# A graph network on one core: two query tiles ahead instead of three, MLP weights sent inside the attention block, result rows turned by halves

## The edit

Three things are joined. First, tile 2's `square`, `bare_rows`, `root`, `normalise` and `store` move from before the units into units 1 to 6, tile 0 is turned before query 2 is made, and tile 2 is turned after unit 5 instead of unit 1. Second, the MLP's weights are laid into the room of `mixer_W` (the projection's weights) and their transfers are issued in the attention block once the tenth projection has been made; the next block no longer issues them. Third, PE waits for one half's `finish` ahead of row tiles 0 to 4 and for the other's ahead of tiles 5 to 9, where it waited for both ahead of tile 0.

```diff
 def last_rows(nc, k, mlp, route, load_more):
             with nc.allow_non_contiguous_dma(reason="one bias value per partition"):
-                mlp.load(sp)
                 route.load(sp)
...
 class Mlp:
+        self.loaded = k.lasting_sem(f"{name}_loaded")
+        first, second = chunks * hidden, self.outs * D
+        self.A = room[:, 0:first].rearrange("p (c f) -> p c f", c=chunks)
+        self.B = room[:, first:first + second].rearrange("p (c d) -> p c d", c=self.outs)
+        self.bb = room[0:PT, first + second:first + second + D]
+        self.ba = room[:, first + second + D:first + second + D + self.outs]
...
-        sp.dma_start(self.A[:], chunks_of(w1)).then_inc(self.loaded, 16)
-        sp.dma_start(self.ba[:], b1.rearrange("(k p) -> p k", p=128)).then_inc(self.loaded, 16)
-        sp.dma_start(self.B[:], chunks_of(w2)).then_inc(self.loaded, 16)
+        sp.dma_start(self.A, chunks_of(w1)).then_inc(self.loaded, 16)
+        sp.dma_start(self.B, chunks_of(w2)).then_inc(self.loaded, 16)
+        sp.dma_start(self.ba, b1.rearrange("(k p) -> p k", p=128)).then_inc(self.loaded, 16)
         send(sp, self.bb, spread(b2, D), self.loaded)
...
 def attention, block.sync:
                 g2.load_arms(sp, 0)
+                sp.wait_ge(projected, NT)
+                with nc.allow_non_contiguous_dma(reason="one bias value per partition"):
+                    mlp.load(sp)
 block.tensor:
                 query(1, 1)
+                turn(0)
                 query(2, 0)
                 query(2, 1)
-                turn(0)
...
                         unit(h, t)
-                        if u in (0, 1):
-                            turn(1 + u)
+                        if u in (0, 5):
+                            turn(1 + u // 5)
...
                     if t == 0:
-                        pe.wait_ge(tidy, 2 * parts)
                         pe.wait_ge(added, NT)
+                    if t % nt == 0:
+                        pe.wait_ge(tidy, 2 * (t // nt + 1))
 block.scalar:
                 root(1)
-                square(2)
-                root(2)
...
-                        if u in (2, 3):
-                            store(u - 1)
+                        if u == 1:
+                            square(2)
+                        if u == 2:
+                            store(1)
+                        if u == 3:
+                            root(2)
+                        if u == 6:
+                            store(2)
 block.vector:
                 dve.wait_ge(turned, 1)
-                bare_rows(2)
-                normalise(2)
...
+                        if u == 1:
+                            bare_rows(2)
+                        if u == 3:
+                            normalise(2)
...
 def program:
-        with nc.sbuf_tensor("GT", [128, 2, N], F32) as GT:
+        with nc.sbuf_tensor("GT", [128, 2, N], F32) as GT, nc.sbuf_tensor("mixer_W", [128, KD, D], F32) as W:
+            mlp = Mlp(k, "gmlp", ..., GT, 2, HID, W[:].rearrange("p c d -> p (c d)"))
```

More of the change, by code:

```diff
@@ L1146, with __init__, open @@
 class Mlp:
[L1149 to L1153, removed]
-        self.outs = hidden // 128
-        self.A, self.B = sb("w1", [128, chunks, hidden]), sb("w2", [128, self.outs, D])
-        self.ba, self.bb, self.G = sb("b1", [128, self.outs]), sb("b2", [PT, D]), sb("h", [128, self.outs, N])
+    def __init__(self, k, name, w1, b1, func, w2, b2, src, chunks, hidden, room):
+        self.k, self.name, self.weights, self.func, self.src, self.chunks = k, name, (w1, b1, w2, b2), func, src, chunks
+        self.loaded = k.lasting_sem(f"{name}_loaded")
+        self.outs = hidden // 128
+        first, second = chunks * hidden, self.outs * D
[3 more added lines that the diff above has]
+        self.ba = room[:, first + second + D:first + second + D + self.outs]
+    def open(self, nc, ctx):
+        self.made, self.stored, self.out, self.added, self.rested = (
+            self.k.sem(f"{self.name}_{s}") for s in ("hidden", "stored", "out", "added", "rested"))
+        self.G = ctx.enter_context(nc.sbuf_tensor(f"{self.name}_h", [128, self.outs, N], F32))
     def load(self, sp):
         w1, b1, w2, b2 = self.weights
-        sp.dma_start(self.A[:], chunks_of(w1)).then_inc(self.loaded, 16)
-        sp.dma_start(self.ba[:], b1.rearrange("(k p) -> p k", p=128)).then_inc(self.loaded, 16)
-        sp.dma_start(self.B[:], chunks_of(w2)).then_inc(self.loaded, 16)
+        sp.dma_start(self.A, chunks_of(w1)).then_inc(self.loaded, 16)
+        sp.dma_start(self.B, chunks_of(w2)).then_inc(self.loaded, 16)
+        sp.dma_start(self.ba, b1.rearrange("(k p) -> p k", p=128)).then_inc(self.loaded, 16)
         send(sp, self.bb, spread(b2, D), self.loaded)
@@ L1205, in vector @@
             for i in range(NT):
-                dve.tensor_tensor(k.X[:, i, :], k.X[:, i, :], self.bb[:], ALU.add).then_inc(self.rested, 1)
+                dve.tensor_tensor(k.X[:, i, :], k.X[:, i, :], self.bb, ALU.add).then_inc(self.rested, 1)
         dve.wait_ge(self.out, t + 1)
@@ L2174, in weigh, with attention @@
                                  op1=ALU.mult).then_inc(self.weights, 1)
-def attention(nc, k, a, hx, AS8, RUN, W, kvS, W2, GT):
+def attention(nc, k, a, hx, AS8, RUN, W, kvS, W2, GT, mlp):
     heads, width = HEADS1, HID // HEADS1
@@ L2662, in program @@
             experts_layer(nc, k, "moe0", EXP0, 2, a["L0_ffn_b_fc"], a["L0_ffn_w_proj"], a["L0_ffn_b_proj"], W1, w1_loaded, None)
-        with nc.sbuf_tensor("GT", [128, 2, N], F32) as GT:
+        with nc.sbuf_tensor("GT", [128, 2, N], F32) as GT, nc.sbuf_tensor("mixer_W", [128, KD, D], F32) as W:
+            mlp = Mlp(k, "gmlp", a["L1_gnn_Wm1"], a["L1_gnn_bm1"], ACT.Relu, a["L1_gnn_Wm2"], a["L1_gnn_bm2"],
+                      GT, 2, HID, W[:].rearrange("p c d -> p (c d)"))
             with ExitStack() as c1:
@@ L2668, in program @@
                 hx, AS8 = tile("hx", [PT, NT, HEADS1, HID // HEADS1 + 1]), tile("AS8", [PT, NT, 2 * HEADS1])
-                RUN, W = tile("RUN", [128, HEADS1, N]), tile("mixer_W", [128, KD, D])
+                RUN = tile("RUN", [128, HEADS1, N])
                 kvS, W2 = tile("kvS", [PT, D]), tile("gat2_W", [128, 2, HID + 2])
                 front(nc, k, a, hx, AS8, RUN, W, kvS, W2, GT)
-                attention(nc, k, a, hx, AS8, RUN, W, kvS, W2, GT)
+                attention(nc, k, a, hx, AS8, RUN, W, kvS, W2, GT, mlp)
             k.recycle()
             with ExitStack() as c1:
-                mlp = Mlp(nc, k, "gmlp", a["L1_gnn_Wm1"], a["L1_gnn_bm1"], ACT.Relu, a["L1_gnn_Wm2"], a["L1_gnn_bm2"],
-                          GT, 2, HID, c1)
+                mlp.open(nc, c1)
                 route = RowRouter(nc, k, "moe1_rt", a["L1_ffn_Wg"], a["L1_ffn_bg"], EXP1, 1, False, c1)
```

## The program it belongs to

```python
h = jax.nn.relu(gat_conv(x, src, dst, W1, a_src1, a_dst1, b1, HEADS))   # 4 heads of 64
h = jax.nn.relu(gat_conv(h, src, dst, W2, a_src2, a_dst2, b2, 1))       # 1 head of 256
h = jax.nn.relu(h @ Wm1 + bm1)
gnn = h @ Wm2 + bm2

phi_q = _l2norm(q)
attn = phi_q * kv[:, None, :]
mix = _layernorm(attn, ln_out_g, ln_out_b) @ w_proj

x = x + gnn + mix
x = x + ffn(_layernorm(x))      # one of 4 experts for each node
```

## The kernel as it stood

| | before |
| --- | --- |
| time, median of 3 (lowest to highest) | 1826.43 us (1825.70 to 1826.88) |
| time of the profiled execution | 1824.7 us |
| span of the profiled execution | 1822.5 us |
| mean granted clock of PE, share of full speed | 0.942 |
| PE busy | 1596.5 us (88%) |
| DVE busy | 945.9 us (52%) |
| ACT busy | 662.5 us (36%) |
| GpSimd busy | 359.8 us (20%) |

### Profiler output for the unedited kernel

One profiled execution on the slowest core, in us unless ns is written; L12 is line 12 of the kernel. 1 busy time (PEld: TensorE's weight loads), 2 busy tenths in 40 slices (PEclk: granted clock), 3 DMA queues, 4 the chain that ended last, 5 costly groups with the idle time before them and its releaser, 6 DMA issues. The chain is left out here.

```text
span 1822.5 us, 18890 instructions
## 1 busy us (share of the span) xinstructions
PE 1596.5 (88%) x6298; PEld 972.4 (53%) x6299; DVE 945.9 (52%) x1881; ACT 662.5 (36%) x1251; POOL 359.8 (20%) x308
## 2 busy tenths in 40 slices
PE   6979999599899998599998699996888899976798
PEld 4545565456565554366664466663444366644464
DVE  7754563999983223211121467654777554556132
ACT  3455553754332111012121243314888534222121
POOL 0577777000000000244442000000000000000454
PEclk9989999899999998699999799998999899988899
DMA  6110000200303332844442911012010100065564
GB/s 179 35 35 2 2 2 2 72 1 1 85 1 104 103 104 52 267 123 124 127 131 63 274 52 34 17 55 56 28 35 8 66 1 28 1 202 177 146 174 125
DMA packets 91316, 140.98 MB, mean 77 GB/s; under 512 B 49480, under 2 KB 61756, under 8 KB 90988
## 3 DMA queue, kind: packets, MB, share of 16 engines
q1 hardware_dynamic: 53190, 92.31, 17.3%
q0 software_dynamic: 34912, 47.66, 10.1%
q10 hardware_dynamic: 3136, 0.01, 0.2%
HBM read 109.35 MB, written 34.10 MB: 79 GB/s over the span
## 5 line engine op out<-in xcount | busy, mean ns | idle before, releaser
L1584 POOL DMA_INDIRECT moe_ring<-normal_rows,LT x40 | 48.6, 1215 | 1150.2 <-DVE LT L1527 1103.1
L274 POOL DMA_INDIRECT edge_list<-KEY,EPOS x160 | 193.8, 1211 | 119.9 <-DVE EPOS L1437 59.2
L1646 PE MATMUL PS<-moe_W,moe_ring 128*125 x480 | 166.4, 497 | 3.0 <-ACT moe_ring L1708 3.0
L1668 PE MATMUL PS<-moe_W,moe_ring 128*125 x480 | 161.6, 486 | 2.1 <-ACT moe_ring L1718 2.1
L343 PE MATMUL PS<-dst_hot,src_hot 125*125 125x500 bf16 (+1 forms) x630 | 124.0, 355 | 21.0 <-DVE dst_hot L471 21.0
L828 PE MATMUL PS<-XN_layer,gcn_block 125*125 125x384 f32 x400 | 135.1, 494 | 0.0
L2282 PE MATMUL PS<-attention_P,hx 125*65 125x500 f32 (+1 forms) x240 | 99.0, 557 | 34.7 <-DVE attention_P L2173 34.6
L1766 DVE TENSOR_TENSOR moe_ring<-PS,moe_ring 125x768 f32<-125x768 f32 x40 | 38.3, 957 | 160.3 <-PE PS L1668 160.3
L1646 PEld LDWEIGHTS PS<-moe_W,moe_ring 128*125 128x125 f32 x480 | 89.0, 192 | 60.7 <-issue 8.5
L1668 PEld LDWEIGHTS PS<-moe_W,moe_ring 128*125 128x125 f32 x480 | 87.0, 188 | 57.1 <-issue 2.6
L343 PEld LDWEIGHTS PS<-dst_hot,src_hot 125*125 125x125 bf16 x630 | 84.0, 142 | 61.7 <-DVE dst_hot L471 24.5
(11 more groups left out here) (350 smaller groups left out, 2789.3 us busy)
## 6 DMA issues: line engine op xcount, KB each, us to landing
moe_W<-in_L_ffn_w_fc SPq DMA_DIRECT2D x8, 1152.0 KB, 7.9
moe_W<-in_L_ffn_w_proj SPq DMA_DIRECT2D x8, 1152.0 KB, 14.1
moe_W<-in_L_ffn_W SPq DMA_DIRECT2D x8, 1152.0 KB, 11.7
normal_rows<-moe_rt_Z SPq DMA_DIRECT2D x20, 336.0 KB
front_YG<-y_rows SPq DMA_DIRECT2D x10, 672.0 KB
attention_arms<-arms_rows SPq DMA_DIRECT2D x10, 546.9 KB
mixer_W<-in_L_mix_w_qkv SPq DMA_DIRECT2D x2, 2304.0 KB, 8.6
X<-in_x SPq DMA_DIRECT2D x5, 672.0 KB
```

Of the source, the lines that this page charges most:

```text
L274: pool.indirect_dma_start(out=k.edge_list, out_offset=bass.IndirectOffsetOnAxis(ap=k.EPOS[:, c:c + 1], axis=0), in_=k.KEY[:, c:c + 1], in_ ...
L1646: mm = pe.matmul(k.PS[0:PT, 2 + j % 2, 0:F0], XT[:, c, :], W1[:, bass.ds(e, 1), c, :].rearrange("p o n -> p (o n)"), start=(c == 0), stop= ...
L1668: mm = pe.matmul(k.PS[0:PT, 5 + h, 0:HALF], GT[:, c, :], W2[:, bass.ds(e, 1), c, h * HALF:(h + 1) * HALF].rearrange("p o n -> p (o n)"), s ...
```

## Timing with the edit

The kernel now needs 0.92% less time.

| | before | after |
| --- | --- | --- |
| time, median (lowest to highest) | 1826.66 us (1825.70 to 1828.56) | 1809.74 us (1807.56 to 1812.39) |
| ratio after to before, 95% interval | | 0.9908 [0.9894, 0.9922] |
| time and span of the profiled execution | 1824.7 and 1822.5 us | 1812.39 and 1810.6 us |
| mean granted clock of PE | 0.942 | 0.944 |
| PE busy | 1596.5 us (88%) | 1598.2 us (88%) |

The kernel became 16.9 us faster; 21.5 us were forecast. The profiled execution of after is the slowest of its four, so its span shows less than the medians do. Its attention block also began later: the square of query tile 0 starts at 1233.73 us, against 1229.32 us before. Times are therefore compared as distances within the block, not as places in the span.

A forecast was written before the change was run, and what follows sets the result against it. The prediction took idle PE as the time to win, with PE busiest in the woven units (35.1 of 40 us). Gains 11.4 + 2.8 + 8.2 - 0.9 = 21.5 us gave 1805 us, range 1799 to 1812.

The forecast's parts named there:

- The term of the units: Head of the units: first exponential 12.4 us earlier, less 1 us lost inside the units, so 11.4 us gained.
- The first unit 12.4 us earlier: Head of the units: with tile 0 stored straight after root(1), the first exponential comes near 1246.4 instead of 1258.80 us.
- I let 1 us of the gain be lost: 11.4: Inside the units: tile 2's added ACT and DVE work, with PE busiest, costs 1 us of the 12.4 us.
- Turns by halves, 2.8 us: Attention block's tail: half of the 5.70 us of turns runs inside PE's wait for finish, 2.8 us gained.
- Weights, 8.2 us: Head of the MLP: PE's 10.24 us wait for weights shrinks to a block change of about 2 us, 8.2 gained.
- 0.9 us for the bias adds on DVE: MLP's start: DVE's ten bias adds (8.78 us) end about when the MLP's first rows come; 0.9 us allowed as loss.
- The rival, a lower clock through the units: Units: PE granted 0.80 instead of 0.96, 30 us more, ending near 1835 us; slower by over 0.2% given chance 0.03.

## Looking back

### Why the prediction was right about the gain and 4.6 us too high

The forecast was 1805 us (1799 to 1812), a gain of 21.5 us in four terms; measured were 1809.74 us, a gain of 16.9 us. The direction, the place of each gain and the range held; one term was wrong by half.

**The main cause of the measured gain is three waits taken away: for the MLP's weights, for the second half's finish, and for the third query tile ahead of the units, whose gain was more than half given back.** From the traces: 8.4 us for the weights (9.8 us from the last copy to the MLP, now 1.4 us), 3.2 us for the turns by halves (10.5 us, now 7.3 us), and 12.5 us for the earlier first unit, of which 7.0 us were lost inside the units. That is 17.1 us; a slightly longer MLP and what lies behind it take 0.8 us back, which leaves 16.3 us of the 16.9 us between the medians. Undone one at a time, the weights cost 7.6 us (1817.35 us with them sent in the next block again); with the query tile made ahead of the units again and both tail parts kept, the kernel took 1815.55 us; with the query tile's move alone 1822.99 us, where the kernel before took 1825.93 us beside them. No run undid the turns by halves alone; their 3.2 us are read from the traces.

That the time fell into the range is in part owed to its width. The term of the units came 5.9 us short, of the 7 us that the range allowed above 1805 us, and the other three came 1.1 us better than forecast.

**The first unit 12.4 us earlier: right.** The forecast went from the end of tile 1's root through one store (2.17 us) and one table load (1.28 us); the trace has exactly these rows, and 12.5 us. The Trainium skill, on its page "ScalarE: Activation LUTs", section "What ACT_TABLE_LOAD costs", gives about 1283 ns for the load, and the trace's 1.28 us agrees; the further 1.38 us that the page adds for a drain are not seen, since the next exponential starts 1.29 us after the load does.

**"I let 1 us of the gain be lost: 11.4": the step that failed.** Of the 12.4 us won ahead of the units the forecast let 1 us be lost inside them; 7.0 us were lost. It priced the moved work of tile 2 against the engines' busy shares in units 8 to 16 (PE 35.1 of 40 us busy), took PE to be the bound, and put the wait of ACT for that tile's turn at nothing. The stretch that it read lies behind units 1 to 6, where the work went, and PE's and ACT's shares hardly changed in it. Busy time by stretch of the kernel after, the same 40 us, 1300 to 1340 (length, PE, weight loads, DVE, ACT, GpSimd, PE's granted clock, transfers):

```profile
1300.00:1340.00 40.00, 35.12 (x105) 16.12 (x104) 28.86 (x33) 32.69 (x41) 0.00 (x0) 0.94 0.07 23
```

What the units paid was not work but a place in PE's list. The change put the turn of tile 2 behind unit 5, and ACT's store of that tile ahead of unit 7's exponentials. (The store did not come from before the units, as the list of the change has it: it stood behind unit 3, where ACT made it at 1274.16 us without a wait.) The exponentials of unit 6 need only unit 3's sums, so ACT gets there two units ahead of PE and must wait for query 3's second half, unit 5 and the turn: 7.10 us. Unit 7's first exponential came 35.4 us behind the first of all, where it had been 30.1 us. The Trainium skill's page "PSUM — Partial Sum Buffer", section "Engine vs sequencer instructions", says that ScalarE's queue is strictly first in, first out and that multiplications keep their program order; the trace agrees, as nothing of unit 7 overtook the waiting store. With the turn moved ahead of query 3's second half, nothing else changed, the wait fell to 1.12 us, unit 7 came at 31.1 us, the units took 327.7 us instead of 335.0 us, and the kernel 1802.23 us. So the 1 us was about right for the moved table loads, square, root and scaling, which with what waits are left cost up to 1.0 us ahead of unit 7; what the forecast left out was the wait.

**Turns by halves, 2.8 us: right,** 3.2 us, and 2.7 to 3.0 us in the traces of the three other kernels that have them. **Weights, 8.2 us: right,** 8.4 us.

**0.9 us for the bias adds on DVE: not needed.** The forecast took them off in case these adds ended behind the MLP's first rows. The router's small loads let DVE start 4.0 us after the block began; the ten adds ended at 1607.2 us, 1.5 us before the MLP's first rows came. The 0.4 us that this stretch did lose are the MLP's own multiplications on PE, 10.79 us instead of 10.38 us.

**The rival, a lower clock through the units, did not come:** the forecast had put 0.80 in place of 0.96, and over the units PE's mean granted clock was 0.95 before and after. What the late turn brought is a short stretch behind ACT's wait (0.72 over 12.3 us).

**Open:** the two kernels with `mixer_W` in its old place (the kernel before and the one with the query tile's move alone) ran the block ahead of the attention, from the first to the last multiplication of its key part, in 182.8 and 183.0 us, and the four with the new place in 184.6 to 187.2 us. In the second 20 us of that block the granted clock was 1.00 in the former and 0.89 to 0.91 in the latter. The place alone was not tried, so whether it costs these 2 to 4 us is not shown. The medians leave little room for a steady cost of that size, since the gains from the attention block on already make up 16.3 of the 16.9 us.

### What to carry to other kernels

When work is moved into a pipelined loop, check for every wait it brings where its producer stands in the other engine's list, and not only how busy the engines are: here the transposes of one tile, placed two entries late in PE's list, took back 5.7 us (4.3 us of waiting and 1.4 us of a slower restart) of 12.5 us, while the moved work itself cost 1 us at most. ACT ran two units ahead of PE here, and with the turn issued earlier its wait fell from 7.10 us to 1.12 us. Weights whose room is free before a block ends should be sent there, as their transfer of 1.4 MB at the head of the next block made up 8.4 us of a 9.8 us wait there.

### What the runs showed of the hardware

A wait on one engine was paid twice. When ACT stood 7.10 us for the turn, PE later idled 6.41 us, and its first six sums afterwards took 3.74 us instead of 2.32 us, at a granted clock of 0.59 from 1291.72 to 1295.30 us, close to the lower of the levels 1.2 and 2.4 GHz; with the shorter wait PE idled 2.23 us and the clock was 1.00 there. Of the 7.3 us by which the units were longer with the late turn than with the earlier one, 4.3 us are the wait at unit 7 and 1.4 us this slower restart. A further 1.7 us go with a granted clock of 0.89 instead of 1.00 in units 11 to 14, which the kernel before shows too; what lowered it there is open.
